# Two staging halves for the normalised rows, and six weight buffers in the feed-forward product

## The diff under test

It has three parts. The prologue and the first step of each pass get two staging places, used by even and odd tiles, with a semaphore for each; the copy of a tile then waits for the transposing DMA of two tiles before. The bf16 copy with row sum of the first half of each tile moves from VectorE to ScalarE, between its two squares. The feed-forward product gets 6 weight buffers: the 4 of before, and two in probs. The diff for the prologue and for the feed-forward part (the first step of a pass is changed like the prologue, with the staging at columns 0 and 4096 of a2):

```diff
     def wchunk_buf(self, idx, depth=4):
         k = idx % depth
         if k < 4:
             return self.wbuf[:, 512 * k:512 * (k + 1)]
+        if depth == 6:
+            return self.probs[:, 1024 + 512 * (k - 4):1024 + 512 * (k - 3)]
         return self.wsmall[:, 512 * (k - 4):512 * (k - 3)]
...
         def _(sync):
+            def dmat(tt):
+                b.wtm(sync, f"pro:x1w:{tt}")
+                if tt % 4 == 0 and tt >= 4:
+                    b.wtm(sync, f"pro:mmkv:{tt // 4 - 1}:{NIC - 1}")
+                stg_ = XS if tt % 2 == 0 else 0
+                st_ = b.s_t if tt % 2 == 0 else b.s_t1
+                b.inc(sync.dma_start_transpose(
+                    out=AP(a1t, 128 * (tt % 4), [[16384, 128], [512, 32], [1, 128]]),
+                    in_=AP(x2t, stg_, [[16384, 128], [128, 32], [1, 128]])),
+                    st_, 16)
+                b.mark(f"pro:dmat:{tt}", st_)
             for t in range(16):
                 for hf in range(2):
                     if t >= 1:
                         b.wtm(sync, f"pro:xfree:{t - 1}:{hf}")
-                        b.wtm(sync, f"pro:xfreed:{t - 1}:{hf}")
+                        if hf == 1:
+                            b.wtm(sync, f"pro:xfreed:{t - 1}:1")
...
                 if t >= 1:
-                    tt = t - 1
...
+                    dmat(t - 1)
+            dmat(15)
...
             def sq(t):
-                for hf in range(2):
-                    b.wtm(sc, f"pro:x:{t}:{hf}")
-                    sc.activation(out=AP(x2t, SQ + 2048 * hf, [[16384, 128], [1, 2048]]),
-                                  in_=b.a3[:, 2048 * hf:2048 * (hf + 1)],
-                                  func=AF.Square,
-                                  accum_out=b.sm[:, 8 + 2 * t + hf:9 + 2 * t + hf])
-                    b.mark(f"pro:xfree:{t}:{hf}", b.s_ds)
+                sc0 = 40 + 2 * (t % 4)
+                stg = XS if t % 2 == 0 else 0
+                b.wtm(sc, f"pro:x:{t}:0")
+                sc.activation(out=AP(x2t, SQ, [[16384, 128], [1, 2048]]),
+                              in_=b.a3[:, 0:2048], func=AF.Square,
+                              accum_out=b.sm[:, 8 + 2 * t:9 + 2 * t])
+                if t >= 2:
+                    b.wtm(sc, f"pro:dmat:{t - 2}")
+                if t >= 4:
+                    b.wtm(sc, f"pro:var:{t - 4}")
+                sc.activation(out=AP(x2t, stg, [[16384, 128], [1, 2048]]),
+                              in_=b.a3[:, 0:2048], func=AF.Copy,
+                              accum_out=b.sm[:, sc0:sc0 + 1])
+                b.mark(f"pro:xfree:{t}:0", b.s_ds)
+                b.wtm(sc, f"pro:x:{t}:1")
+                sc.activation(out=AP(x2t, SQ + 2048, [[16384, 128], [1, 2048]]),
+                              in_=b.a3[:, 2048:4096], func=AF.Square,
+                              accum_out=b.sm[:, 9 + 2 * t:10 + 2 * t])
+                b.mark(f"pro:xfree:{t}:1", b.s_ds)
...
             for t in range(16):
                 sc0 = 40 + 2 * (t % 4)
-                for hf in range(2):
-                    b.wtm(v, f"pro:x:{t}:{hf}")
-                    if t >= 1 and hf == 0:
-                        b.wtm(v, f"pro:dmat:{t - 1}")
-                    v.tensor_scalar(out=AP(x2t, XS + 2048 * hf, [[16384, 128], [1, 2048]]),
-                                    in0=b.a3[:, 2048 * hf:2048 * (hf + 1)],
-                                    scalar1=0.0, scalar2=0.0, op0=ALU.add,
-                                    op1=ALU.add,
-                                    accum_out=b.sm[:, sc0 + hf:sc0 + hf + 1])
-                    b.mark(f"pro:xfreed:{t}:{hf}", b.s_dv)
+                stg = XS if t % 2 == 0 else 0
+                b.wtm(v, f"pro:x:{t}:1")
+                if t >= 2:
+                    b.wtm(v, f"pro:dmat:{t - 2}")
+                v.tensor_scalar(out=AP(x2t, stg + 2048, [[16384, 128], [1, 2048]]),
+                                in0=b.a3[:, 2048:4096],
+                                scalar1=0.0, scalar2=0.0, op0=ALU.add,
+                                op1=ALU.add,
+                                accum_out=b.sm[:, sc0 + 1:sc0 + 2])
+                b.mark(f"pro:xfreed:{t}:1", b.s_dv)
...
                 for ic in range(NIC):
                     idx = og * NIC + ic
-                    if idx < 4:
-                        b.wtm(g, f"{pp}o:mmo:7:{28 + idx}")
+                    if idx < 6:
+                        b.wtm(g, f"{pp}o:mmo:7:{28 + idx if idx < 4 else 24 + idx}")
                     else:
-                        pg, pi = divmod(idx - 4, NIC)
+                        pg, pi = divmod(idx - 6, NIC)
                         b.wtm(g, f"{pp}f:mmfb:{pg}:{pi}")
...
-                    buf = ((og * NIC + ic) % 4) * 512
+                    wb_ = b.wchunk_buf(og * NIC + ic, 6)
```

More of the change, by code:

```diff
@@ L133, in __init__ @@
         self.s_t = mk("s_t")
+        self.s_t1 = mk("s_t1")
         self.s_we = mk("s_we")
@@ L147, in __init__ @@
         self.semmap = {s.name: s for s in
-                       [self.s_x, self.s_x1, self.s_c, self.s_t, self.s_we, self.s_wo,
+                       [self.s_x, self.s_x1, self.s_c, self.s_t, self.s_t1, self.s_we, self.s_wo,
                         self.s_w2, self.s_w3, self.s_w4, self.s_w5, self.s_w6,
@@ L310, in _ @@
             for s in range(4):
+                b.wtm(te, f"pro:dmat:{4 * s + 2}")
                 b.wtm(te, f"pro:dmat:{4 * s + 3}")
@@ L414, in _ @@
                 for hf in range(2):
-                    v.tensor_scalar(out=AP(x2t, XS + 2048 * hf, [[16384, 128], [1, 2048]]),
-                                    in0=AP(x2t, XS + 2048 * hf, [[16384, 128], [1, 2048]]),
+                    v.tensor_scalar(out=AP(x2t, stg + 2048 * hf, [[16384, 128], [1, 2048]]),
+                                    in0=AP(x2t, stg + 2048 * hf, [[16384, 128], [1, 2048]]),
                                     scalar1=b.stats[:, 2 * t:2 * t + 1],
@@ L486, in _, with dmat @@
             b.mark(f"{pp}i:masks", b.s_c)
+            def dmat(tt):
+                b.wtm(sync, f"{pp}i:x1w:{tt}")
+                st_ = b.s_t if tt % 2 == 0 else b.s_t1
+                b.inc(sync.dma_start_transpose(
+                    out=AP(a1t, 128 * tt, [[16384, 128], [512, 32], [1, 128]]),
+                    in_=AP(a2t, 4096 * (tt % 2), [[16384, 128], [128, 32], [1, 128]])),
+                    st_, 16)
+                b.mark(f"{pp}i:dmat:{tt}", st_)
             for t in range(4):
@@ L490, in _ @@
                         b.wtm(sync, f"{pp}i:xfree:{t - 1}:{hf}")
-                        b.wtm(sync, f"{pp}i:xfreed:{t - 1}:{hf}")
+                        if hf == 1:
+                            b.wtm(sync, f"{pp}i:xfreed:{t - 1}:1")
                     sx = b.s_x if hf == 0 else b.s_x1
@@ L499, in _ @@
                 if t >= 1:
[L500 to L511, removed]
+                    dmat(t - 1)
+            dmat(3)
         @b.block.gpsimd
@@ L537, in sq @@
             def sq(t):
[L538 to L544, removed]
+                stg = 4096 * (t % 2)
+                b.wtm(sc, f"{pp}i:x:{t}:0")
+                sc.activation(out=AP(x2t, 0, [[16384, 128], [1, 2048]]),
+                              in_=b.a3[:, 0:2048], func=AF.Square,
+                              accum_out=b.sm[:, 8 + 2 * t:9 + 2 * t])
+                if t >= 2:
+                    b.wtm(sc, f"{pp}i:dmat:{t - 2}")
+                sc.activation(out=AP(a2t, stg, [[16384, 128], [1, 2048]]),
+                              in_=b.a3[:, 0:2048], func=AF.Copy,
+                              accum_out=b.sm[:, 40 + 2 * t:41 + 2 * t])
+                b.mark(f"{pp}i:xfree:{t}:0", b.s_ds)
+                b.wtm(sc, f"{pp}i:x:{t}:1")
+                sc.activation(out=AP(x2t, 2048, [[16384, 128], [1, 2048]]),
+                              in_=b.a3[:, 2048:4096], func=AF.Square,
+                              accum_out=b.sm[:, 9 + 2 * t:10 + 2 * t])
+                b.mark(f"{pp}i:xfree:{t}:1", b.s_ds)
                 b.mark(f"{pp}i:sq:{t}", b.s_ds)
@@ L573, in _ @@
             for t in range(4):
[L574 to L583, removed]
+                stg = 4096 * (t % 2)
+                b.wtm(v, f"{pp}i:x:{t}:1")
+                if t >= 2:
+                    b.wtm(v, f"{pp}i:dmat:{t - 2}")
+                v.tensor_scalar(out=AP(a2t, stg + 2048, [[16384, 128], [1, 2048]]),
+                                in0=b.a3[:, 2048:4096],
+                                scalar1=0.0, scalar2=0.0, op0=ALU.add,
+                                op1=ALU.add,
+                                accum_out=b.sm[:, 41 + 2 * t:42 + 2 * t])
+                b.mark(f"{pp}i:xfreed:{t}:1", b.s_dv)
                 b.wtm(v, f"{pp}i:sq:{t}")
@@ L599, in _ @@
                 b.wtm(v, f"{pp}i:sqrt:{t}")
-                if t >= 1:
-                    b.wtm(v, f"{pp}i:dmat:{t - 1}")
                 for hf in range(2):
-                    v.tensor_scalar(out=AP(a2t, 2048 * hf, [[16384, 128], [1, 2048]]),
```

(17 more changed lines are left out.)

## The program it belongs to

```python
x = x + layernorm(attn(layernorm(x)))     # 32 heads, causal, K and V through a 512-wide latent
x = x + layernorm(ffn(layernorm(x)))

# ffn: one dense 4096x4096 product, a bias, and a rank-16 top-2-of-8 expert term
logits = x_flat @ W_router.T
combine = top2_normalised(softmax(logits))
h = einsum('nd,erd->ner', x_flat, A)
out = x_flat @ W_base.T + b_base + einsum('ner,eor->no', h * combine, B) * 2
```

## Baseline

| what | value |
|---|---|
| time, median of 2 runs (lowest, highest) | 4635.25 us (4619.12, 4651.37) |
| time of the profiled execution | 4581.03 us |
| its span | 4579.2 us |
| spans of the 8 cores | 4542.7 to 4579.2 us |
| granted TensorE clock, mean of each core | 0.784 to 0.788 |
| TensorE matmuls, busy | 2721.0 us (59%) |
| VectorE, ScalarE, GpSimd, busy | 1283.1, 803.7, 903.6 us |
| chain that ended last: TensorE, DMA, VectorE, issue | 41%, 22%, 20%, 12% |
| in the chain: weight chunks of the feed-forward product | 9% |
| in the chain: transposing DMAs a from x | 3% |

### One profiled run, no edit

The page is one execution under the profiler, slowest core; times in us unless marked ns, Lnnn a source line. Parts: engine busy times, 40 slices in busy tenths (PEclk is TensorE's granted clock), DMA queues, the critical chain, the costliest instruction groups (busy, mean ns, idle before and its releaser), DMA issues.

```text
span 4579.2 us, 36341 instructions; the slowest of 8 cores (4542.7 to 4579.2 us)
## 1 busy us (share of the span) xinstructions
PE 2721.0 (59%) x9902; PEld 921.3 (20%) x9902; DVE 1283.1 (28%) x1940; ACT 803.7 (18%) x1079; POOL 903.6 (20%) x1707
## 2 busy tenths in 40 slices
PE   1333535965666688137771288587787888036761
PEld 0111202321111233012220133121111233012220
DVE  3222752024444400420004200433334200420004
ACT  2110020013333200210001100454554300210001
POOL 0111003530000145013330155000000145013330
PEclk9766667986676799569895699687877899569995
DMA  9776028960000199346663799000000199346662
GB/s 170 154 154 118 7 61 156 131 90 1 1 1 1 23 125 125 84 63 88 85 87 88 180 126 127 6 1 1 1 1 1 26 125 127 78 67 82 86 89 85
DMA packets 399886, 345.53 MB, mean 75 GB/s; under 512 B 173520, under 2 KB 388688, under 8 KB 389200
## 3 DMA queue, kind: packets, MB, share of 16 engines
q0 software_dynamic: 255344, 223.54, 36.6%
q1 hardware_dynamic: 144352, 119.68, 9.6%
HBM read 516.20 MB, written 16.78 MB: 116 GB/s over the span
## 4 chain that ended last, share of the span: by engine, by line
PE 41%; DMA 22%; DVE 20%; issue 12%; POOL 2%; ACT 2%; DVEq 1%; SPq 0%; POOLq 0%; ACTq 0%
DMA wbuf<-wb_t 9%; PE pb L825 7%; PE pb L649 7%; PE pb L727 6%; PE pb L701 6%; DVE recb L52 5%; DVE a L52 5%; DVE sm L52 5%; PE pb L723 5%; PE pb L1160 4%; DMA a<-x 3%; PE pb L740 3%; DVE x L52 2%; DMA a<-a 2%; DMA wbuf<-wkv_t 2%
## 5 line engine op out<-in xcount | busy, mean ns | idle before, releaser
L52 DVE CAST a<-pb 128x512 bf16<-128x512 f32 x208 | 143.9, 692 | 1798.2 <-PE pb L1168 745.3
L52 ACT ACTIVATE probs<-pb,bvec 128x512 bf16<-128x512 f32 x768 | 529.3, 689 | 670.1 <-PE pb L701 598.2
L1160 PE MATMUL pb<-wbuf,a 128*128 128x512 bf16 x2048 | 533.2, 401 | 161.2 <-DMA wbuf<-wb_t 156.3
L809 POOL DMA_DIRECT2D wbuf<-wo_t x256 | 135.3, 530 | 1529.5 <-PE pb L825 1465.1
L649 PE MATMUL pb<-a,wbuf 128*128 128x512 bf16 x1024 | 257.1, 407 | 302.0 <-DMA a<-a 249.1
L962 POOL DMA_DIRECT2D wbuf<-wb_t x512 | 270.9, 532 | 771.8 <-PE pb L1160 720.3
L723 PE MATMUL pb<-probs,V 128*128 128x512 bf16 x768 | 325.5, 424 | 90.4 <-DVE probs L52 89.6
L52 DVE TENSOR_TENSOR probs<-probs,masks 128x512 bf16<-128x512 bf16 x512 | 217.8, 425 | 474.2 <-ACT probs L52 466.2
L701 PE MATMUL pb<-a,KT 128*128 128x512 bf16 x768 | 333.4, 435 | 3.7 <-ACT probs L52 3.7
L318 PE MATMUL pb<-a,wbuf 128*128 128x512 bf16 x512 | 148.0, 439 | 313.1 <-DMA a<-x 266.6
L727 PE MATMUL pb<-probs,onesb 128*1 128x512 bf16 x768 | 318.6, 415 | 0.0
(11 more groups left out here) (89 smaller groups left out, 2019.2 us busy)
## 6 DMA issues: line engine op xcount, KB each, us to landing
wbuf<-wb_t POOLq DMA_DIRECT2D x512, 128.0 KB, 3.4
a<-x SPq DMA_DIRECT2D x32, 1024.0 KB, 6.8
wbuf<-wq_t POOLq DMA_DIRECT2D x256, 128.0 KB, 4.3
wsmall<-wq_t POOLq DMA_DIRECT2D x256, 128.0 KB, 4.4
a<-xq SPq DMA_DIRECT2D x32, 1024.0 KB, 6.7
wbuf<-wo_t POOLq DMA_DIRECT2D x256, 128.0 KB, 4.2
wsmall<-wo_t POOLq DMA_DIRECT2D x256, 128.0 KB, 4.3
wbuf<-wkv_t POOLq DMA_DIRECT2D x128, 128.0 KB, 3.3
```

The costliest lines, as they stand in the source:

```text
L52: ins = f(*a, **k)
L809: b.inc(g.dma_start(out=b.wchunk_buf(idx, 8), in_=b.wo_h[128 * hc:128 * (hc + 1), 512 * og:512 * (og + 1)]), sem, 16)
L1160: ins = te.matmul(out=b.pb[tc][:], lhsT=AP(a1t, 512 * ic + 128 * tc, [[16384, 128], [1, 128]]), rhs=b.wbuf[:, buf:buf + 512], start=False, ...
```

## A guess before measuring

The prediction took feed-forward weight-chunk waits and, in normalised tiles, the transposing DMA on the copy's path as bounds. Savings of 115 us for chunks and 65 us for tiles sum to 180 us, giving 4455 us, range 4390 to 4540 us.

## Timing with the edit

New time over old: 0.940, so faster.

The kernel after takes 4401.32 us (median of 11 runs, 4308.23 to 4534.86) against 4640.24 us before (median of 10 runs beside them). The ratio is 0.940, with a 95% interval of 0.9355 to 0.9445; it leaves out runs in which one die's clock was disturbed, which the medians contain. The profiled execution took 4313.22 us against 4581.03, its span 4311.1 us against 4579.2, and the granted clock of the cores stayed at 0.784 to 0.788.

What follows compares the result with a forecast made beforehand.

Steps and rivals of the forecast that it cites:

- The bound of the feed-forward product: Feed-forward matmuls wait for weight chunks: TensorE idle 161.2 us, 156.3 of it for chunk DMA, with DMA engines busy only 0.65.
- The drain at each output group stays: Feed-forward product: the drain at each of 16 output groups remains, because the next group's loads are issued behind the bias rows.
- I take three quarters of the 156 us: 115 us: Feed-forward product: six buffers bring loads near TensorE's pace but not wholly, removing 115 us of the 156 us chunk waits.
- The tiles' period: Normalised tiles: second staging place shortens the interval from 15.85 to 12.5 us, 50 us over 15 intervals.
- The forecast's floor: Normalised tiles: the period can't fall to 9 us, as DMA engines are busy 0.70 of that stretch, 11.1 us per tile.
- the 9 us for a second tile made ready during the matmuls: Three later prologue stages: some 9 us saved at each, bringing the tile terms to 77 us.
- ScalarE's extra copy [...] lengthens each tile's own latency; I keep 65 us: Normalised tiles: ScalarE has room for the copy, but each tile's latency grows, so 65 of 77 us are kept.
- The contrary case: Loads and transposes serialise, tiles keep 15.85 us, half the chunk waits go: 78 us, about 4557 us; within 2% had chance 0.08.

## Review

### Why the prediction was right in direction and too small

The kernel after is faster by 6.0% (ratio 0.940, 0.9355 to 0.9445); the forecast was 3.9%, and the time fell below its range. The main cause: loads of weight chunks that run six ahead of the matmuls instead of four. Alone, that part brought a ratio of 0.9648 (0.961 to 0.9686), about 161 us. The second cause is the second staging place of the normalised tiles: with the tile parts alone the ratio was 0.9761 (0.967 to 0.9851), about 110 us.

- **The bound of the feed-forward product: right.** The forecast read it as waits for chunks while the DMA engines had room. With four ahead its stretch in the first pass took 395.3 us with the DMA engines at 0.66, with six ahead and nothing else changed 311.8 us at 0.78, and with the same six places but only five ahead 348.6 us at 0.72. The Trainium skill, "SBUF — State Buffer", section "The DMA setup-cost knee", gives every transfer a roughly fixed part that doesn't scale with its bytes, mostly its completion; on that reading, more loads ahead hide waiting rather than ask for bandwidth. The rows fit it as far as they go: a chunk's landing rose only from a median of 3.4 us to 4.1, while the stretch moved 107 GB/s in place of 87. No run here parts the fixed from the variable share.
- **The drain at each output group stays: right.** TensorE waited 57.7 us for the bias rows before and 56.6 us after.
- **"I take three quarters of the 156 us: 115 us": the step that failed most.** The waits were sized well: the idle time ahead of the product's matmuls fell from 161.2 us to 37.5. The term was not: the two stretches lost 162 us, 125 of idle time and 37 of TensorE's busy time, and the forecast put a change of busy time at nothing. The trace accounts for the 37 us. The matmuls of the two stretches stood in 310 unbroken runs before and in 130 after (waits for chunks fell from 237 to 75). Four matmuls alone between two waits are busy for 1.02 us; in a run of 128, each sixteen start 3.45 us after the sixteen before them, which is 0.86 us for four. So each break adds an estimated 0.16 us, and 180 fewer breaks are 29 us. The other 8 us are the clock: its mean hardly changed, but the stretches are shorter, so that it stood at the lower of its two levels (1.2 GHz, not 2.4) for 92 us in place of 106. There 192 matmuls started in place of 231, and in a run each starts 0.43 us after the one before, where it is 0.22 us at the upper level. The Trainium skill, "TensorE: Matmul & The Clock Gate", section "Step-by-step: what each phase is for", says that an isolated matmul can't hide its drain, which in a stream overlaps the next one's fill; the 1.02 against 0.86 us agrees in direction, but the ends of matmuls are modelled in the profile, so it does not prove the size.
- **The tiles' period, "I put it at 12.5 us": the mechanism right, the size too cautious.** It came out at 11.25 us in the second pass (15.85 before). The forecast's floor, 11.1 us of DMA work per tile, was read too high: it took the DMA engines' share of 0.70 from a window that ends in the queries' weight loads, and over the three tile intervals alone (2540.60 to 2588.78 us of before) the share is 0.64. That is 10.3 us per tile, and with VectorE making both copies the tiles came at 10.1 us; that the 11.25 lies near the 11.1 is chance. The first steps of the passes lost 27 us where 20 were forecast, the prologue's tile stretches 62 us where it was 57, with the 9 us for a second tile made ready during the matmuls in it.
- **"ScalarE's extra copy [...] lengthens each tile's own latency; I keep 65 us": right.** Some 12 us were held back for it. With two places and VectorE copying both halves the ratio was 0.9754 (0.9694 to 0.9814), against 0.9761 (0.967 to 0.9851) with ScalarE's copy, and these intervals can't show 12 us. The traces do: with ScalarE's copy the first steps of the two passes took 118.6 us in place of 111.4 and the prologue 372 in place of 368, some 11 us in all (medians of eight cores). The first transposing DMA came 19.5 us after the load in place of 17.0, and the tiles followed at 11.25 us in place of 10.1. By this estimate the change would be some 11 us faster without this part of it; no run had VectorE's copy together with six buffers.
- **The part on ScalarE alone brings little.** With ScalarE's copy but one staging place the ratio was 0.9963 (0.9939 to 0.9988): the copy waits for the transposing DMA like VectorE's, and ScalarE's second square stands behind it.
- **Left out: the prologue's matmuls, 19 us.** Their four stretches fell from 195.7 to 176.6 us, 15 of it TensorE's busy time (147.9 to 132.5), at a granted clock of 0.81 to 0.90 before and 0.92 to 0.96 after. The clock accounts for the busy time: 116 of the 512 matmuls started at its lower level before and 43 after, and 73 times the 0.21 us between the levels is 15 us. Over the eight cores the medians differ less, by 15 us in all, with 84 such matmuls before and 43 after. The term comes with the second staging place: in the three other kernels with a single place (six buffers alone, six buffers with five loads ahead, ScalarE's copy with one place) the median of the four stretches together was 184 to 187 us, in the three kernels with two places 170 to 174. TensorE had been idle some 57 us ahead of each of the later stretches before and 41 after, and in three of the four the loads of the next tile no longer start inside the stretch. Which of the two matters was not tried.
- **The contrary case** was that loads and transposes would take turns on the DMA engines and the tiles keep 15.85 us. They overlap: a prologue stage that moved 191 GB/s moves 268, and its DMA engines' share rose from 0.78 to full.

The stretches of the trace lost 270 us where the sum had 180. Of the 90 us that it fell short, 47 are in the feed-forward term (162 against 115), 24 in the tiles (89, with ScalarE's copy in them, against the 65 kept), and 19 in the prologue's matmuls.

### What to carry to other kernels

Where a matmul loop waits for streamed chunks and the DMA engines have idle time, divide the round trip of a buffer (end of the matmuls, issue, landing, next matmuls) by the number of loads allowed ahead and compare it with the matmuls of one chunk: here four, five and six ahead gave 395, 349 and 312 us for the same stage. Price a wait at more than its length: here each break between matmuls added an estimated 0.16 us of busy time, and the shorter stretch had fewer matmuls at the lower clock. Where a copy waits for a DMA that reads its buffer, a second buffer takes that DMA off the path, and the stage falls towards what its DMA engines need, which their busy share tells in advance if the window holds that stage and nothing else. Moving the copy to another engine behind the same wait brought 17 us where the second buffer brought some 110, and once the wait was gone, the copy between ScalarE's two squares cost some 11 us against VectorE's.

### What was not expected of the hardware

The transposing DMAs and the 1 MB loads, in one queue, overlapped on the DMA engines: a stage of four tiles went from 56.5 us at a DMA share of 0.78 to 40.2 us at 1.06, a share that says the engines were full. It was not free: the prologue's loads landed after a median of 7.8 us in place of 6.8 and its transposing DMAs after 8.3 in place of 7.0, and in the second pass the issue of one transposing DMA, 6.52 us of SyncE's queue, stands in the chain ahead of the next load. And the same number of matmuls kept TensorE busy 37 us less at nearly the same mean clock: they came in 130 runs in place of 310, and fewer of them at the lower clock level.
